# fp32r parts for the feed-forward output product and the spread of the k norms, with new instruction orders

**Trace summary.** One profiled execution on the slowest core, in us unless ns is written; L12 is line 12 of the kernel. 1 busy time (PEld: TensorE's weight loads), 2 busy tenths in 40 slices (PEclk: granted clock), 3 DMA queues, 4 the chain that ended last, 5 costly groups with the idle time before them and its releaser, 6 DMA issues. The chain is left out here.

```text
span 1263.0 us, 21152 instructions
## 1 busy us (share of the span) xinstructions
PE 955.9 (76%) x5937; PEld 678.4 (54%) x5937; DVE 861.9 (68%) x2060; ACT 594.9 (47%) x1729; POOL 635.9 (50%) x616
## 2 busy tenths in 40 slices
PE   7232212999456666699999998687789999998786
PEld 5011002999445555356666766454356666666453
DVE  6778612777644444588888885575598888884686
ACT  3221200444122222377788777222277877776232
POOL 1677765344477775356666663100356666663000
PEclk9656555999755555799999999899799999999899
DMA  9961113877311111222222220000232222220001
GB/s 270 254 175 51 51 46 97 223 246 249 101 53 52 52 52 44 67 68 68 68 68 68 68 68 2 1 1 0 72 74 65 66 67 69 66 66 1 9 26 33
DMA packets 107435, 100.31 MB, mean 79 GB/s; under 512 B 29666, under 2 KB 78028, under 8 KB 107340
## 3 DMA queue, kind: packets, MB, share of 16 engines
q1 hardware_dynamic: 99004, 82.18, 24.4%
q0 software_dynamic: 8192, 16.76, 4.7%
q10 hardware_dynamic: 144, 0.25, 0.1%
HBM read 33.94 MB, written 31.65 MB: 52 GB/s over the span
## 5 line engine op out<-in xcount | busy, mean ns | idle before, releaser
L1267 ACT ACTIVATE at_pr<-at_p_s,at_bias,at_sc 128x128 f32<-128x128 f32 x512 | 227.1, 461 | 1.6 <-DVE at_bias L1402 1.6
L1035 POOL TENSOR_TENSOR at_pr<-at_pr,at_rinv 128x512 f32<-128x512 f32 x128 | 138.9, 1086 | 161.9 <-DVE at_rinv L1410 161.8
L301 POOL DMA_INDIRECT xbuf<-ds_x1tok,ds_dest x128 | 128.6, 1004 | 74.2 <-issue 40.0
L786 POOL DMA_INDIRECT rc_rows<-obuf,r_ix x128 | 124.8, 975 | 48.7 <-issue 38.7
L1029 POOL TENSOR_TENSOR at_kT<-at_kT,at_t 128x512 f32<-128x512 f32 x64 | 82.0, 1280 | 70.5 <-DMA at_t<-at_ut 64.8
L1330 DVE TENSOR_TENSOR at_ut<-at_ring,r_tab 128x512 f32<-128x512 f32 x128 | 88.1, 688 | 37.5 <-ACT at_sq L1236 28.5
L1236 ACT ACTIVATE at_sq<-at_ring 128x512 f32<-128x512 f32 x128 | 76.6, 599 | 74.4 <-PE at_ring L1080 71.8
L1267 ACT ACTIVATION_READ_ACCUMULATOR at_pr<-at_p_s,at_bias,at_sc 128x1 f32 x512 | 107.3, 210 | 0.0
L1278 ACT ACTIVATE at_prT<-at_p_t 128x512 f32<-128x512 f32 x128 | 77.1, 602 | 60.2 <-PE at_p_o L1159 40.8
L893 ACT ACTIVATE rc_hr<-rc_p_w,r_bias 128x32 f32<-128x32 f32 x128 | 36.8, 287 | 141.6 <-PE rc_p_w L876 141.6
L1397 DVE TENSOR_REDUCE at_nm<-at_p_s 128x4 f32<-128x512 f32 x128 | 82.2, 684 | 11.4 <-PE at_p_s L1134 11.4
(11 more groups left out here) (217 smaller groups left out, 2385.0 us busy)
## 6 DMA issues: line engine op xcount, KB each, us to landing
at_t<-at_ut SPq DMA_DIRECT2D x512, 64.0 KB, 2.0
xbuf<-ds_zero SPq DMA_DIRECT2D x5, 2048.0 KB, 17.6
ex_xe<-xbuf SPq DMA_DIRECT2D x32, 320.0 KB, 3.1
obuf<-ex_oe SPq DMA_DIRECT2D x32, 320.0 KB, 2.3
ex_we<-in_L_ffn_w SPq DMA_DIRECT2D x96, 64.0 KB, 2.6
ds_xtok<-in_x SPq DMA_DIRECT2D x4, 512.0 KB, 6.0
xbuf<-ds_x1tok,ds_dest POOLq DMA_INDIRECT x128
r_xc<-in_x SPq DMA_DIRECT2D x4, 512.0 KB
```

Source lines behind the costliest of these rows:

```text
L301: pool.indirect_dma_start(xbuf, bass.IndirectOffsetOnAxis(ap=dest[:, b, k:k + 1], axis=0), x1tok[:, b, :], None, bounds_check=SLOTS - 1, o ...
L786: pool.indirect_dma_start(rows[:, u, k, :], None, obuf, bass.IndirectOffsetOnAxis(ap=r.ix[:, c, k:k + 1], axis=0)).then_inc(s_g[u], 16)
L1035: pool.tensor_tensor(pr[:, b % 2, j, :, :], pr[:, b % 2, j, :, :], rinv[:, b % 2, j, :, None].to_broadcast([N, 4, N]), ALU.mult).then_inc( ...
L1267: e = act.activation(pr[:, b % 2, j, c, :], p_s[half(b, j) % 3][:, 128 * c:128 * c + 128], ACT.Exp, scale=sc8[:, g % 2, u, j, c:c + 1], bi ...
```

**Timings so far.**

- time, median of 3 runs: 1267.36 us (1266.79 to 1268.03)
- profiled execution: 1264.83 us, span 1263.0 us
- PE busy: 955.9 us, 76%
- DVE busy: 861.9 us, 68%
- ACT busy: 594.9 us, 47%
- POOL busy: 635.9 us, 50%
- attention of layer 0: about 550 to 795 us of the span
- feed-forward of layer 0: about 795 to 880 us
- attention of layer 1: about 900 to 1165 us
- feed-forward of layer 1: about 1165 to 1260 us
- 700 to 710 us (attention): busy of 10 us: PE 10.00, DVE 9.00, ACT 8.04, POOL 5.83, clock 1.00
- 820 to 830 us (feed-forward, layer 0): PE 8.10, DVE 7.38, ACT 2.65, POOL 1.01, clock 1.00
- 1220 to 1230 us (feed-forward, layer 1): PE 8.56, DVE 8.07, ACT 3.25, POOL 1.01, clock 1.00

**Task.**

```python
def reference(x, cond, ...):
    def route_layer(x):                     # L0: gated wavelet, then 32 experts, top 4 of 32, capacity 640 (cut)
        ...
    def attend_layer(x, wqkv, qs, ksc, wo, lg, lb, w1, b1, w2, b2):   # L1, twice
        h = shift_token(x)
        q, k, v = to_heads(jnp.split(h @ wqkv, 3, axis=-1))           # 8 heads of 64
        q, k = l2norm(q) * qs, l2norm(k) * ksc
        q, k = rotary_xpos(q, k)
        x = x + local_attention(q, k, v) @ wo                         # softmax(8 q.k + mask) v, window 64
        h = shift_token(x)
        h = (h - h.mean(-1)) / jnp.sqrt(h.var(-1) + 1e-05) * lg + lb
        a, g = jnp.split(h @ w1 + b1, 2, axis=-1)                     # 2 x 341 columns
        return x + (a * gelu(g)) @ w2 + b2
    x = x + route_layer(wavelet(x, cond))
    x = x + attend_layer(attend_layer(recurrence(x)))                 # x is (32, 128, 128) float32
    return x
```

**Modification.** Feed-forward: the output product, one fp32 product for each chunk, becomes three fp32r products. ACT rounds the gated values `hm` to `hm_high`, POOL subtracts to `hm_low`; the weights are split once at the start of the stage. PE's order puts the hidden product of the next block's first chunk between the first and second output chunk. On DVE `bn_stats` of block j + 2 stand behind the residual of block j; `bn_aggr` and the rest stay at the beginning of the turn. POOL's power of block j + 1 stands behind the first `gated_low` of block j.

Attention: the spread of the k norms over the partitions, one fp32 product of 32 rows for each of four chunks, becomes two fp32r products (`rh` by ACT, `rl` by POOL; the matrix holds 0 and 1024, so it needs no remainder). All engines have new orders, and the ring's items too.

```diff
             dve.tensor_copy(r.ident_h[:, :], ident)
+            dve.tensor_copy(r.spread[:, :], r.sel[:, 64:192])
@@ -914,28 +915,28 @@
     for s in range(AFIRST, ALAST):
         g, u = divmod(s, 4)
         if u == 0:
-            put(g + 1, "q", 2)
-            put(g + 1, "q", 1)
+            put(g + 1, "q", 3)
             put(g + 1, "ss")
+            put(g, "v", 3)
         elif u == 1:
-            put(s - 2, "out")
             put(g + 1, "v", 2)
             put(g + 1, "v", 0)
+            put(g + 1, "rq")
+            put(s - 2, "out")
+            put(g + 1, "rk", 3)
+            put(g + 1, "rk", 0)
         elif u == 2:
-            put(g + 1, "rk", 3)
             put(g + 1, "rk", 1)
-            put(g + 1, "rq")
-            put(g + 1, "rk", 0)
             put(g + 1, "rk", 2)
             put(g + 2, "k", 3)
...
@@ -1019,6 +1021,14 @@
                 pool.tensor_tensor(hl[:, g % 2, :, :], xl[:, 4 * g:4 * g + 4, 0:N], hh[:, g % 2, :, :],
                                    ALU.subtract).then_inc(s_hl, 1)
 
+            def root_low(g):
+                if not 0 <= g < J:
+                    return
+                pool.wait_ge(s_rh, g + 1)
+                if g >= 1:
+                    pool.wait_ge(s_fill, last_norm(g - 1) + 1)
+                pool.tensor_tensor(rl[:, :], rr[:, :], rh[:, :], ALU.subtract).then_inc(s_rl, 1)
+
             def add(w, g, c):
                 if not 0 <= g < J:
                     return
@@ -1038,26 +1048,27 @@
             for s in range(AFIRST, ALAST):
                 g, u = divmod(s, 4)
                 if u == 0:
-                    add("k", g, 0)
-                    divide(s - 3, 1)
-                    divide(s - 2, 0)
-                    add("q", g, 3)
-                    low_part(g + 1)
+                    add("k", g + 1, 0)
+                    add("k", g + 1, 2)
+                    divide(s + 1, 0)
+                    divide(s + 1, 1)
+                    add("q", g + 1, 0)
                 elif u == 1:
-                    add("q", g, 2)
-                    add("q", g, 1)
-                    divide(s - 3, 1)
-                    divide(s - 2, 0)
+                    root_low(g + 1)
+                    low_part(g + 2)
+                    divide(s + 1, 0)
+                    add("q", g + 1, 2)
+                    add("q", g + 1, 3)
+                    divide(s + 1, 1)
...
@@ -1113,9 +1124,10 @@
                 if not 0 <= g < J:
                     return
                 to = claim(item["rk", g, c])
-                pe.wait_ge(s_r, g + 1)
+                pe.wait_ge(s_rl, g + 1)
                 rows = slice(32 * c, 32 * c + 32)
-                pe.matmul(to[:, :], sel[rows, 64:192], rr[rows, :], start=True, stop=True).then_inc(s_fill, 1)
+                pe.matmul(to[:, :], r.spread[rows, :], rh[rows, :], start=True, stop=False)
+                pe.matmul(to[:, :], r.spread[rows, :], rl[rows, :], start=False, stop=True).then_inc(s_fill, 1)
 
             def scores(b):
@@ -1175,45 +1187,45 @@
             for s in range(AFIRST, ALAST):
                 g, u = divmod(s, 4)
                 if u == 0:
-                    transpose_p(s, 0)
                     output(s - 1)
-                    project("q", g + 1, 2)
-                    project("q", g + 1, 1)
+                    project("q", g + 1, 3)
                     scores(s + 2)
                     transpose_p(s, 1)
                     square_sums(g + 1)
+                    project_v(g, 3)
                 elif u == 1:
-                    out_project(s - 2)
                     project_v(g + 1, 2)
                     project_v(g + 1, 0)
+                    output(s - 1)
                     transpose_p(s, 0)
                     scores(s + 2)
+                    q_norms(g + 1)
+                    transpose_p(s, 1)
+                    out_project(s - 2)
+                    k_norms(g + 1, 3)
+                    k_norms(g + 1, 0)
                 elif u == 2:
-                    output(s - 2)
...
+            def root_high(g):
+                if not 0 <= g < J:
+                    return
+                act.wait_ge(s_r, g + 1)
+                if g >= 1:
+                    act.wait_ge(s_fill, last_norm(g - 1) + 1)
+                act.activation(rh[:, :], rr[:, :], ACT.Copy).then_inc(s_rh, 1)
...
                 g, u = divmod(s, 4)
                 if u == 0:
-                    keep_pT(s - 1, 1)
-                    square("q", g + 1, 3)
-                    exps(s + 1, 0)
-                    square("q", g + 1, 2)
-                    keep_pT(s, 0)
-                    square("q", g + 1, 1)
-                    exps(s + 1, 1)
-                    keep_pT(s, 1)
-                elif u == 1:
-                    exps(s + 1, 0)
+                    exps(s + 2, 0)
                     logarithm(g + 1)
                     first_root(g + 1)
                     root_squared(g + 1)
-                    exps(s + 1, 1)
-                    keep_pT(s, 0)
                     high_part(g + 2)
+                    keep_pT(s + 1, 0)
+                    root_high(g + 1)
+                    exps(s + 2, 1)
+                elif u == 1:
                     keep_pT(s, 1)
+                    exps(s + 2, 0)
...
@@ -1363,7 +1384,8 @@
                     return
                 dve.wait_ge(s_w, g + 1)
                 if g >= 1:
-                    dve.wait_ge(s_fill, last_norm(g - 1) + 1)
+                    dve.wait_ge(s_rl, g)
+                    dve.wait_ge(s_fill, item["rq", g - 1, 0] + 1)
                 dve.scalar_tensor_tensor(out=rr[:, :], in0=nw[:, :], scalar=1.5, in1=r0[:, :],
                                          op0=ALU.add, op1=ALU.mult).then_inc(s_r, 1)
@@ -1433,47 +1455,47 @@
             for s in range(AFIRST, ALAST):
                 g, u = divmod(s, 4)
                 if u == 0:
-                    residual(s - 3)
-                    rotate("k", g + 1, 0)
+                    invert(s, 0)
+                    rotate("k", g + 1, 2)
                     maxima(s + 1)
-                    keep_v(g, 3)
-                    rotate("q", g + 1, 3)
-                    keep_o(s - 1)
+                    rotate("q", g + 1, 0)
                     invert(s, 1)
-                    keep_v(g, 1)
                     rotate("q", g + 1, 2)
                 elif u == 1:
+                    keep_o(s - 2)
+                    keep_v(g, 1)
                     maxima(s + 1)
-                    rotate("q", g + 1, 1)
+                    rotate("q", g + 1, 3)
+                    floor(g + 1)
                     invert(s, 0)
                     invert(s, 1)
-                    floor(g + 1)
-                    residual(s - 2)
+                    keep_v(g, 3)
...
@@ -1489,6 +1511,8 @@
         ht = kit.sb("ht", [N, 2, 4, D])
         hn_high, hn_low = kit.sb("hn_high", [D, 2, 512], F32R), kit.sb("hn_low", [D, 2, 512], F32R)
         gg, hm = kit.sb("gg", [128, 3, 512]), kit.sb("hm", [128, 3, 512])
+        hm_high, hm_low = kit.sb("hm_high", [128, 3, 512], F32R), kit.sb("hm_low", [128, 3, 512], F32R)
+        w2_high, w2_low = kit.sb("w2_high", [128, 3, D], F32R), kit.sb("w2_low", [128, 3, D], F32R)
         res, ot = kit.sb("res", [D, 2, 512]), kit.sb("ot", [N, 2, 4, D])
         p_t, p_n = kit.ps("p_t", [N, 4, D]), kit.ps("p_n", [D, 512])
         p_a = [kit.ps(f"p_a{i}", [128, 512]) for i in range(2)]
@@ -1497,6 +1521,7 @@
         (s_mh, s_tok, s_st, s_mv, s_vs, s_rs, s_ht, s_back, s_hh, s_hl, s_w1, s_gelu, s_hm, s_d, s_x, s_res, s_r,
          s_ot) = (kit.sem(n) for n in (
              "mh", "tok", "st", "mv", "vs", "rs", "ht", "back", "hh", "hl", "w1", "gelu", "hm", "d", "x", "res", "r", "ot"))
+        s_w2h, s_w2l, s_gh, s_gl = (kit.sem(n) for n in ("w2h", "w2l", "gh", "gl"))
         s_out = [kit.sem(f"out{u}") for u in range(2)]
         TURNS = J // 2
         block = ctx.enter_context(nc.Block())
@@ -1525,12 +1550,31 @@
             pool.memset(minus_half[:, :], -0.5).then_inc(s_mh, 1)
             pool.wait_ge(s_mh, 1)
 
+            def power(j, u):
+                pool.wait_ge(s_vs, j + 1)
+                wait(pool, s_ht, j - 1)
+                pool.tensor_tensor(rs[:, u, :], vs[:, u, :], minus_half[:, :], ALU.pow).then_inc(s_rs, 1)
+
+            def gated_low(j, c):
+                w = FCHUNKS[c][1] - FCHUNKS[c][0]
+                pool.wait_ge(s_gh, 3 * j + c + 1)
+                wait(pool, s_d, j)
+                pool.tensor_tensor(hm_low[0:w, c, :], hm[0:w, c, :], hm_high[0:w, c, :], ALU.subtract).then_inc(s_gl, 1)
+
+            power(0, 0)
+            for c, (lo, hi) in enumerate(FCHUNKS):
+                pool.wait_ge(s_w2h, c + 1)
+                pool.tensor_tensor(w2_low[0:hi - lo, c, :], w2[0:hi - lo, c, :], w2_high[0:hi - lo, c, :],
+                                   ALU.subtract).then_inc(s_w2l, 1)
+
             def turn(i):
                 for u in range(2):
                     j = 2 * i + u
```

(119 more changed lines are left out.)

54 lines of the change are left out of this document (26 added, 28 removed).

**Forecast.** The prediction took PE to bound attention and a loop through the engines to bound feed-forward. Attention's -19 us and feed-forward's +46 us gave net +27 us, so 1294 us, range 1265 to 1314.

**Effect.** Run time went up by 5.0%.

The change made the kernel slower: 1331.53 us (1326.5 to 1335.52) against 1267.69 us before, ratio 1.0501, interval 1.0465 to 1.0538. The forecast was 1294 us, with a range from 1265 to 1314.

What follows compares the result with a forecast made beforehand.

Steps and rivals of the forecast that it cites:

- Feed-forward is bound by a loop through the engines, not by PE.: Feed-forward: the loop through the engines sets block time, about 11.8 us in layer 0 and 14 us in layer 1.
- The 46 us forecast for feed-forward: Feed-forward, both layers: the longer loop adds 8 x 2.1 + 8 x 3.7 = +46 us.
- A lower granted clock would add to it.: Feed-forward: with PE emptier, a lower granted clock would add to the loss; no size given.
- The power behind the low part costs 1.2 us: Feed-forward, layer 0 loop: POOL's power waiting behind the first low part costs 1.2 us of the 2.1 us more.
- the output chunks behind the hidden product 1.75 us: Feed-forward, layer 0 loop: two output chunks standing behind the next hidden product on PE cost 1.75 us.
- Attention gives 0.9 to 1.9 us a group, -19 us.: Attention, 16 groups: cheaper k spread on PE saves 0.9 to 1.9 us each, -15 to -30 us, taken as -19.
- the rival that would have given 1255 us: Attention: new order removes hidden PE stalls, nearing DVE's 26.5 us a group, -58 us; no own chance, faster overall 0.13.
- What the split is worth: Feed-forward: cheaper output products help little, since PE is busy for only 81% of a layer 0 block.

**Why the prediction had the right sign and was too small.**

The main cause of the 64 us is two places in the order of instructions in feed-forward, which lengthen the loop that ties one block to the next. With both put back, the power ahead of the first low part on POOL and the last two output chunks ahead of the next hidden product on PE, and all else as changed, the kernel took 1267.3 us instead of 1331.5, within 3 us of before. The power's place alone is 45 us of it (1286.5 us with only that put back). The rest of the change nearly cancels out: the new attention and the moved statistics gain 21 us together (1243.8 us with these two alone), and the split of the output product costs 23.5 us on top of them (1267.3 us).

The forecast was 37 us too low. By the runs 27 us of that are the clock, 9 us attention and 3 us the loop of feed-forward, together 39; the kernel before was 2 us faster when these runs were made, which makes up the difference.

- *Feed-forward is bound by a loop through the engines, not by PE.* Right. By adding up that loop from rows I had a block at 11.8 us in layer 0 and about 14 in layer 1. With useless products that keep PE busy, blocks took 12.17 and 14.2 us at a granted clock of 1.00. The 46 us forecast for feed-forward compare with 1304.4 - 1255.6 = 49 us there (that kernel against the one with the new attention alone). The 0.4 us missing in layer 0 lie on PE: I went by way of the next input's low part, 2.8 us from its high part to the finished output, but PE's own row of twelve products took 3.2 us, with the low part ready before PE came to it. In layer 1 I also took the block of before as 10.3 us; it was 9.93.
- *A lower granted clock would add to it.* This is the step that failed: I named it, gave it no number, and left it out of the sum and mostly out of the range. PE stands idle for 1.9 us behind the first output chunk, 0.8 us behind the transposes and 1.5 us ahead of the last hidden chunk in a block of layer 0, where before it had one pause of 1.4 us; in layer 1 the pauses are 1.9, 0.8 and 2.2 us. In each settled block the products behind them then start 0.43 us apart instead of 0.23, on the loop: seven or eight in a block of layer 0, thirteen or fourteen in one of layer 1. The clock over the two stages was 0.88 and 0.79, where before it was 1.00. Filling the gaps took 1.4 us off a block of layer 0, 2.9 us off one of layer 1, and 27 us off the kernel. The Trainium skill ("TensorE: Matmul & The Clock Gate", the section on HAM oscillation) describes this: waits inside a loop let the clock gate close again in each round, so the next round starts cold. The trace agrees with that, though the waits of the example there are of 3 to 5 us and these of 2.2 us at most. The price was to be had from the trace of before, where the first hidden products of feed-forward are 0.43 us apart:

```profile
803.64 0.63 PE L1561 MATMUL ff_p_a<-ff_hn_high,r_w1g_low 128*128 128x512 f32 x1
804.07 0.63 PE L1562 MATMUL ff_p_a<-ff_hn_high,r_w1g_high 128*128 128x512 f32 x1
```

The loop as I had added it up held 0.5 us of hidden products and 1.6 us of output products, some nine starts at 0.23 us. At 0.43 us each they are 1.8 us more a block, an estimate of 29 us over the 16 blocks, and the forecast would have been about 1323 us.
- *The power behind the low part costs 1.2 us, the output chunks behind the hidden product 1.75 us.* Both were real. The power's place cost 12.17 - 10.87 = 1.3 us a block in layer 0 by itself, and as much again through the clock: with it put back, layer 0 ran at 1.00 with no filler. The place of the hidden product cost 2.3 us a block in layer 0 with the fp32 product (11.07 against 8.77), 41 us over the kernel (1285.2 against 1243.8), but only 19 us with the split (1286.5 against 1267.3), since then the last low part on POOL comes late in any case. The two terms don't add as I added them.
- *Attention gives 0.9 to 1.9 us a group, -19 us.* The spread fell from 2.77 to 1.69 us and the group from 32.18 to 31.15 us, so the steady part is at the lower bound: 1.03 us a group. No run separates the spread from the new orders; that the two differences agree (1.08 and 1.03 us) only speaks for the spread. And not all of the 2.77 us was the price of products: in the second pair of before one product started 0.66 us behind the other, since it waited for a bank that DVE had to release. The new attention alone made the kernel only 9.7 us faster. In the changed kernel the first seven intervals between groups of layer 0 gave 8.2 us, and the tail from the last high part to the end of the stage took 2.6 us more (74.7 to 77.3 us). Some 9 us of the miss are this term. I also read the group as 30.1 us; the starts of the high parts, 627.11 and 659.29 us, make it 32.18. That did not enter the sum, but the rival that would have given 1255 us (DVE's 26.5 us a group as the new limit) was worked out from it; over a group of 32.18 us DVE was busy for 28.3. It did not come: over three groups of after PE was busy for 99% and DVE for 92%.
- *What the split is worth.* Cheaper output products buy nothing where PE isn't the limit, and they put a copy of 0.62 us on ACT and a subtraction of 1.28 us on POOL between each gate and its product. Everything else being equal, the split made the kernel 23.5 us slower (1267.3 against 1243.8 us). The third part of the change, the moved statistics, is a gain: with them and the new attention, and nothing else, the kernel took 1243.8 us against 1255.6 with the new attention alone, 7 us of it in the feed-forward stages.

Not settled: which of the changes at the ends of an attention stage costs its 2.0 to 2.6 us, which part of the new attention gives the steady 1.03 us, and why stages that are the same in two kernels differ by up to 4 us between their traces.

**What to carry to other kernels.**

Where one block is tied to the next by single buffers, add up the whole loop, on every engine in program order, before a cheaper product is bought with work on others; an instruction of 1 us behind another that waits for someone else (here the power behind the low part) may cost more than all the work that the change saves. When such a loop grows and the work on TensorE does not, price its products on the loop at the lower clock as well: here that was 27 of 64 us. And test the parts of a mixed change one by one: this one held 21 us of gain, in attention and the moved statistics, under a loss of 64.

**What the runs showed of the hardware that I had not expected.**

Useless products made the kernel faster: 12 to 15 more of them a block raised the granted clock from 0.88 and 0.79 to 1.00 and took 27 us off (1331.5 to 1304.4 us). Pauses of PE of 1.9, 0.8 and 1.5 us in a block of 13.6 us went with the lower clock in every settled block; with the power put back they were 0.7, 0.8 and 1.5 us in a block of 10.87 us, and the clock stayed at 1.00. Products of fp32r with 512 columns started 0.43 us apart at the lower clock and 0.23 us at the higher. The Trainium skill ("TensorE: Matmul & The Clock Gate", "Wait — 56ns, not 53.3ns?") has 426.7 and 215.7 ns for 512 columns, and does not name fp32r; the first agrees, the second is a little longer here.

POOL's subtraction took 1.27 us for 85 partitions and 1.28 us for 128, so the third chunk, a third smaller, was no cheaper. In attention a subtraction of the same shape took 1.18 us, in the kernel before and in the changed one; why it is shorter there stays open.
